# The causal mask of the peak scores moves from VectorE's maximum to a TensorE matmul

## What was changed

The diagonal peak matmul leaves its accumulation open, and a second matmul of two constant tiles (`mask_kq` as weights, `pick` as the moving data, both 128x128, fp16) adds the mask to the last 128 columns of that block in PSUM. All peak blocks are then read by the plain maximum. The tile `mask_qk`, the three tiles `sums` and the steps that built the mask tile go.

```diff
-        self.mask_qk = sb("mask_qk", [P, CH])
...
-        self.sums = [sb(f"sums{i}", [P, CH], BF16) for i in range(SLOTS)]
...
                         last = nc.tensor.matmul(slot[w % SLOTS][:, at:at + wd],
                                                 qst[c % BUFS][:, column(n, h), P * i:P * (i + 1)],
-                                                kst[seg][:, PAIR * n + h // SHARE, 0:wd], start=True, stop=True)
+                                                kst[seg][:, PAIR * n + h // SHARE, 0:wd], start=True, stop=seg < c)
+                        if seg == c:
+                            last = nc.tensor.matmul(slot[w % SLOTS][:, at + wd - P:at + wd], mask_kq[:, :],
+                                                    first.pick[:, :], start=False, stop=True)
                     last.then_inc(peak_scored, 1)
...
-                        if seg == cells[g][0]:
-                            dve.sem_inc(gate, 1)
-                            last = nc.vector.tensor_tensor_reduce(out=sums[w % SLOTS][:, at:at + wd], in0=src,
-                                                                  in1=mask_qk[:, CH - wd:CH],
-                                                                  scale=1.0, scalar=LOWEST, op0=ALU.add, op1=ALU.max,
-                                                                  accum_out=dst)
-                        else:
-                            last = nc.vector.tensor_reduce(dst, src, AX.X, ALU.max)
+                        last = nc.vector.tensor_reduce(dst, src, AX.X, ALU.max)
                     last.then_inc(peak_read, 1)
```

More of the change, by code:

```diff
@@ L36 @@
 MA_K, SLOPE, EPS = 0.02, 0.02, 1e-5
-MASKED = -1.0e30
 NS = 3
@@ L694, in make_masks @@
                 def make_masks():
-                    tiles = (first.ident, first.pick, first.mask_qk, first.mask_kq)
+                    tiles = (first.ident, first.pick, first.mask_kq)
                     for tile in tiles:
                         nc.gpsimd.memset(tile[:, :], 0.0).then_inc(first.consts, 1)
-                    pool.wait_ge(first.consts, 4)
+                    pool.wait_ge(first.consts, 3)
                     for tile, value in ((first.ident, 1.0), (first.pick, MASK_HALF)):
@@ L702, in make_masks @@
                                                 ).then_inc(first.consts, 1)
-                    own = first.mask_qk[:, CH - P:CH]
-                    nc.gpsimd.affine_select(out=own, in_=own, compare_op=ALU.is_ge, fill=MASKED, base=0,
-                                            pattern=[[-1, P]], channel_multiplier=1).then_inc(first.consts, 1)
                     nc.gpsimd.affine_select(out=first.mask_kq[:, :], in_=first.mask_kq[:, :], compare_op=ALU.is_ge,
@@ L708, in make_masks @@
                                             ).then_inc(first.consts, 1)
-                    pool.wait_ge(first.consts, 8)
+                    pool.wait_ge(first.consts, 6)
                 def make_fill():
-                    steps = [8]
+                    steps = [6]
                     def done(op):
@@ L951, in attention_stage @@
     PAIR = QH // SHARE
-    LOWEST = -3.0e38
     cells = [(c, n) for c in range(CPB) for n in range(NQ)]
@@ L1078, in attention_stage @@
         added = [sb(f"added{i}", [P, C]) for i in range(2)]
-        pmax, nmax, npart, mrow, sums = first.pmax, first.nmax, first.npart, first.mrow, first.sums
-        ident, mask_kq, mask_qk = first.ident, first.mask_kq, first.mask_qk
+        pmax, nmax, npart, mrow = first.pmax, first.nmax, first.npart, first.mrow
+        ident, mask_kq = first.ident, first.mask_kq
         score = [ctx.enter_context(nc.psum_tensor(f"score{i}", [P, 2, CH], FP32)) for i in range(2)]
```

## The computation

```python
scores = jnp.einsum('bhtd,bhsd->bhts', q, k) * scale
scores = jnp.where(causal, scores, NEG_INF)
attn = jax.nn.softmax(scores, axis=-1)
y = jnp.einsum('bhts,bhsd->bhtd', attn, v)
```

## Where the time went without the edit

| what | value |
|---|---|
| time, median of 3 runs | 629.52 us (628.02 to 631.89) |
| profiled execution: span of the slowest core, core 3 | 630.1 us |
| profiled execution: spans of the 8 cores | 616.3 to 630.1 us |
| TensorE matmuls (PE) | 559.0 us busy (89%), 3740 instructions |
| VectorE (DVE) | 471.3 us busy (75%), 1197 instructions |
| ScalarE (ACT) | 363.5 us busy (58%), 426 instructions |
| TensorE clock, mean granted on core 3 | 0.948 of full speed |

### One profiled run, no edit

How to read it: one execution, slowest core, us unless ns; L and a number is a source line. 1 busy time by engine, 2 the same in 40 slices (tenths; PEclk the granted TensorE clock), 3 DMA queues, 4 the chain that set the end, 5 groups by cost and what they waited for, 6 DMA issues and landing times. The chain is left out here.

```text
span 630.1 us, 10417 instructions; the slowest of 8 cores (616.3 to 630.1 us)
## 1 busy us (share of the span) xinstructions
PE 559.0 (89%) x3740; PEld 248.2 (39%) x3740; DVE 471.3 (75%) x1197; ACT 363.5 (58%) x426; POOL 64.2 (10%) x92
## 2 busy tenths in 40 slices
PE   2999968888999999999999999999999867837767
PEld 1557642333333333333333333333333323236555
DVE  4775849869999999999999998888888333144454
ACT  1456535645777667677677777677687754800011
POOL 7410113000110001010000000000000011010111
PEclk9999985989999999999999999999999997986779
DMA  7279860810070000050000000040000393099971
GB/s 224 82 205 209 282 199 4 103 34 19 21 112 21 2 17 18 2 104 16 18 1 18 2 18 1 1 151 1 2 17 1 75 188 106 2 144 179 175 138 52
DMA packets 52101, 46.69 MB, mean 74 GB/s; under 512 B 4881, under 2 KB 50194, under 8 KB 52050
## 3 DMA queue, kind: packets, MB, share of 16 engines
q1 hardware_dynamic: 49010, 40.26, 31.7%
q0 software_dynamic: 1200, 3.93, 1.8%
q10 hardware_dynamic: 1840, 1.84, 1.0%
HBM read 27.00 MB, written 18.88 MB: 73 GB/s over the span
## 5 line engine op out<-in xcount | busy, mean ns | idle before, releaser
L1326 ACT ACTIVATE prob<-score,expscale 128x1024 f32<-128x1024 f32 (+3 forms) x320 | 299.9, 985 | 139.8 <-PE score L1203 70.3
L1351 DVE TENSOR_REDUCE pmax<-slot 128x1 f32<-128x512 f32 x384 | 248.4, 685 | 23.5 <-PE slot L1176 21.8
L1176 PE MATMUL slot<-kst,qst 128*128 128x512 f16 (+3 forms) x640 | 197.4, 361 | 12.7 <-PEq L288 5.0
L1203 PE MATMUL score<-qst,kst 128*128 128x512 f16 (+3 forms) x640 | 177.3, 351 | 1.5 <-ACT prob L1326 1.4
L1221 PE MATMUL acc<-prob,val 128*32 128x512 f32 (+3 forms) x1280 | 150.8, 543 | 0.0
L1346 DVE CUSTOM_DVE_ANT_0 sums<-slot,mask_qk 128x256 bf16<-128x256 f32 (+3 forms) x256 | 115.0, 486 | 14.9 <-PE slot L1176 11.8
L1176 PEld LDWEIGHTS slot<-kst,qst 128*128 128x128 f16 x640 | 58.5, 99 | 165.4 <-DVE pmax L1351 80.7
L1203 PEld LDWEIGHTS score<-qst,kst 128*128 128x128 f16 x640 | 61.0, 99 | 52.0 <-ACT prob L1326 9.8
L1207 PE MATMUL score<-mask_kq,pick 128*128 128x128 f16 x256 | 51.4, 222 | 0.0
L1297 POOL DMA_DIRECT2D y_scratch<-yt x15 | 8.3, 555 | 385.4 <-ACT yt L1310 385.4
L1221 PEld LDWEIGHTS acc<-prob,val 128*32 128x32 f32 x1280 | 25.4, 108 | 48.6 <-issue 38.2
(11 more groups left out here) (151 smaller groups left out, 399.5 us busy)
## 6 DMA issues: line engine op xcount, KB each, us to landing
y_scratch<-yt POOLq DMA_DIRECT2D x15, 256.0 KB, 2.6
kst<-k_scratch SPq DMA_DIRECT2D x24, 128.0 KB, 5.1
qst<-q_scratch SPq DMA_DIRECT2D x24, 128.0 KB, 6.4
m_kst<-ka_part_scratch SPq DMA_DIRECT2D x24, 128.0 KB, 8.8
m_qst<-qa_part_scratch SPq DMA_DIRECT2D x24, 128.0 KB, 9.0
x_all<-x_in SPq DMA_DIRECT2D x4, 512.0 KB, 7.6
xn_scratch<-xn SPq DMA_DIRECT2D x4, 512.0 KB, 6.9
q_scratch<-part SPq DMA_DIRECT2D x8, 256.0 KB, 4.3
```

The source lines that it names most:

```text
L1176: last = nc.tensor.matmul(slot[w % SLOTS][:, at:at + wd], qst[c % BUFS][:, column(n, h), P * i:P * (i + 1)], kst[seg][:, PAIR * n + h // S ...
L1203: last = nc.tensor.matmul(score[half][:, e, 0:wd], keys, qst[c % BUFS][:, column(n, 2 * half + e), t0:CH], start=True, stop=not diag)
L1326: nc.scalar.activation(prob[(2 * b + half) % (2 * PROBS)][:, :, 0:wd], score[half][:, :, 0:wd], ACT.Exp, scale=first.expscale[:, :]).then_ ...
L1351: last = nc.vector.tensor_reduce(dst, src, AX.X, ALU.max)
```

## Timing with the edit

Change in run time: +1.2%.

The change makes the kernel slower by a little over one per cent: the ratio to the kernel before is 1.0123, with a 95% interval from 1.0066 to 1.0181. On the 631.89 us of the kernel before that is 7.8 us (4.2 to 11.4). Of the five runs after (median 641.8 us) two, of 659.05 and 654.92 us, had one half of the chip slowed by a lower clock; the ratio is taken without them and is the figure to use.

A forecast was written before the change was run, and what follows sets the result against it. It took TensorE and VectorE to run nearly level where the change acts, with TensorE paying: 14 us of mask matmuls, less 3.5 absorbed by waits and 2.5 gained on VectorE, make 8 us more, 637.5 us, between 630 and 645.

The forecast's parts named there:

- A mask matmul holds TensorE for 0.055 us, not the 0.22 us of its row: TensorE, read from mask matmul starts in the scores: 0.055 us each, so 256 more in the peaks are 14 us.
- Its weight load is hidden: TensorE's mask matmuls: the weight load adds no time to the 0.055 us between starts.
- TensorE's waits for VectorE absorb a quarter: Diagonal units, coupled by three PSUM slots: TensorE's waits absorb perhaps a quarter of the 14 us, 3.5 us.
- The plain maximum saves 0.01 us per reduction, and the accumulator reads nothing: VectorE's 256 diagonal reductions: about 0.01 us less each, some 3 us (2.5 in the sum); accumulator reads off the path.
- The rival, that VectorE is the limiter and the matmuls vanish: Diagonal units: matmuls vanish in TensorE's waits for free slots, kernel about 627 us; chance of within 1% 0.35.
- All 256 mask matmuls cost the same: Peaks on TensorE: one cost of 0.055 us was applied to all 256 added mask matmuls, 14 us.

## Review

### Why the prediction was right

The forecast was 637.5 us, 8 us more than the 629.52 it started from, from three terms: 14 us for the mask matmuls on TensorE, a quarter of that taken up by waits, and some 2.5 us gained on VectorE. The measured ratio of 1.0123 is 7.8 us on the 631.89 us of the kernel before in the runs made beside it. **The main cause is TensorE's time.** The attention goes through 16 cells of 512 query rows by 4 heads; over 13 inner ones, the same work in every kernel, the mask matmuls alone, with VectorE's operation left as it was, added 8.6 us; the plain maximum alone took away 1.9; both together made the stretch 7.2 us longer (366.8 to 374.0).

- *A mask matmul holds TensorE for 0.055 us, not the 0.22 us of its row.* Right. Read from the starts of consecutive matmuls where the scores are masked, it held in the peaks (the scores whose row maxima VectorE takes) too: two in 0.11 us. Doing each of them twice added 9.4 us to the 13 cells, where 192 more at 0.0555 us are 10.7; 204 more of the same matmul in the scores, with nothing else changed, added 9.2. Had the listed length been taken, the term would have been 256 x 0.22 = 56 us.
- *Its weight load is hidden.* Right: from a mask matmul's start to the next matmul's, which has another weight tile to load, it is 0.05 to 0.06 us. The Trainium skill ("TensorE: Matmul & The Clock Gate", section "Back-to-back issue gap") states about 81 ns per matmul of 128 columns for a stream that loads weights for each; this trace differs, and its 0.055 us decides.
- *TensorE's waits for VectorE absorb a quarter.* A little too much for the 13 cells: 81% showed with the mask matmuls alone, so a fifth was absorbed, and 88% of a second set showed. This term was a guess at the coupling; no row fixed it. Scaled to the 192 diagonal blocks of the 13 cells, the forecast's terms give 10.7 - 2.7 - 1.9 = 6.1 us; 7.2 were measured.
- *The plain maximum saves 0.01 us per reduction, and the accumulator reads nothing.* Right in what it was used for, and the step that mattered most: with the plain maximum and no mask matmul the 13 cells became 1.9 us shorter, 0.0097 us per reduction. VectorE itself gives back 0.013 us from start to start, so the estimate was a little low there, and three quarters of it shows. The 21 us of accumulator reads in their row lie beside other operations of VectorE, whose busy time fell by 1.9 us. The Trainium skill ("Vector Engine (DVE) Microarchitecture Reference", section "5.2 Measured stream behaviour on trn2") gives 1.0417 ns per column and about 75 ns per instruction, the same for one and two sources: 0.608 us for 512 columns, an estimate from that page, and both operations measured 0.60 to 0.61.
- *The rival, that VectorE is the limiter and the matmuls vanish.* Wrong for the whole, yet half true in places: the eighth cell, which has 10 mask matmuls in the peaks (0.56 us), grew by 0.07 us, while 16 more matmuls in the scores lengthened the same cell by 0.74. The two halves tell why: the mask matmuls alone lengthened it by 0.28 us, half of what they hold, and the plain maximum alone shortened it by 0.21, twice its average per reduction. That TensorE waits for VectorE there is the likely reading (its rows leave 0.6 us of that cell idle before), but it was not tried by itself.
- *All 256 mask matmuls cost the same.* Not so, and the forecast has no term for it: 57 of them lie ahead of the first cell's copy of accumulated sums, and there nothing of them showed. With the mask matmuls alone that opening stretch took 27.84 to 28.33 us, before 27.88 to 28.04; TensorE's granted clock in it was 0.86 to 0.91 of full where it had been 0.67 to 0.68. With the whole change it became 0.7 us shorter (medians of the cores). So some 3 of the forecast's 14 us did not show, and that its 8 us met the measured 7.8 so closely is partly luck: 7.2 us lie in the 13 cells, and what the rest of the ends adds is lost in their scatter.
- *Where the forecast could not reach.* The ends of the attention and the stage after it wait for DMA and scatter by several microseconds between cores, so the whole time shows the effect with an interval of 4.2 to 11.4 us; only the inner cells show it to a tenth.

### What to carry to other kernels

What an operation cost TensorE and VectorE here is the distance from its start to the next start, not the length in its row (0.055 us against 0.22 for a mask matmul), and a row whose instructions mostly start together with their successors was worth next to nothing when it was removed. Moving work from one engine to another pays only if the old place gave time back: here a fused add and maximum cost VectorE nearly the same as a plain maximum (0.61 against 0.60 us for 512 columns), so the mask had been nearly free there. Where one engine shows 98% busy and the other 90%, coupled by a few buffers, as on core 3 in the 13 cells, expect most of what is added to the first to show (here 81 to 88%), and check by adding the same operation once more. Count first how many of the added operations lie in such a stretch: 57 of 256 did not, and cost nothing that showed.

### What the runs showed of the hardware that was not expected

The opening stretch, from the first peak matmul to the first cell's copy of accumulated sums, in which few scores run beside the peaks, became shorter with the change, though 57 matmuls were added in it: 27.88 to 28.04 us on the eight cores before, 27.21 to 27.47 after. Core 3 before and after (stretch, length, busy time of PE, PEld, DVE, ACT, POOL, granted clock, DMA):

```profile
91.97:119.97 28.00, 25.91 (x138) 9.39 (x139) 25.32 (x123) 15.06 (x16) 5.15 (x10) 0.67 0.34 63
```

```profile
92.31:119.78 27.47, 24.39 (x195) 13.40 (x196) 24.55 (x69) 15.28 (x16) 5.15 (x10) 0.88 0.35 64
```

TensorE ran 57 matmuls more and yet was busy for less time (24.39 us against 25.91), at another granted clock. Before, the clock stands at the lower of its two levels (0.50, which is 1.2 GHz) up to 110.6 us. After, it rises to the upper one (2.4 GHz) at 95.5 us, while TensorE works through the first peak blocks and their mask matmuls; it falls back at 102.4, after a stretch with waits for VectorE, and rises again at 105.8. A mask matmul is listed with 0.31 us at the lower level and 0.22 at the upper:

```profile
95.36 0.31 PE L1173 MATMUL slot<-pick,mask_kq 128*128 128x128 f16 x1
...
95.67 0.22 PE L1173 MATMUL slot<-pick,mask_kq 128*128 128x128 f16 x1
```

Both VectorE's operation and the clock show in the run with the plain maximum and no mask matmul, whose cores differ in the clock: the stretch took 27.09 and 27.38 us on the two cores granted 0.67 of full speed, 26.64 and 26.92 on those granted 0.68 and 0.69, and 26.18 to 26.46 on the four granted 0.74 to 0.81. At the clock of before that is 0.6 to 0.9 us less, and 57 diagonal reductions at 0.013 us less are 0.7; the rest goes with the clock. With the mask matmuls and VectorE's old operation the clock was 0.86 to 0.91, and yet the stretch took 27.84 to 28.33 us, as before: what 57 mask matmuls cost was made up by the clock or hidden in TensorE's waits, and no run set these two apart.
